# A graph network in one launch: edge lists in three pieces, counts on ScalarE, weights folded and rows measured beside other passes

**Profiler page.** How to read it: one execution, slowest core, us unless ns; L and a number is a source line. 1 busy time by engine, 2 the same in 40 slices (tenths; PEclk the granted TensorE clock), 3 DMA queues, 4 the chain that set the end, 5 groups by cost and what they waited for, 6 DMA issues and landing times. The chain is left out here.

```text
span 5795.7 us, 79483 instructions
## 1 busy us (share of the span) xinstructions
PE 4336.6 (75%) x17851; PEld 2944.8 (51%) x17852; DVE 3370.2 (58%) x8334; ACT 2345.2 (40%) x6701; POOL 2589.7 (45%) x2713
## 2 busy tenths in 40 slices
PE   0795699888869767676769687757777777594899
PEld 0332455555544444444444354535555555594898
DVE  6999666656545544444435575548888888412222
ACT  0454576644432343434431121245555554243333
POOL 0000577777760477777770000047777775003111
PEclk9998899999989898989879798876666666797999
DMA  1001333443351233343351000045555553201110
GB/s 55 0 1 51 108 105 106 102 109 106 106 95 37 88 106 106 105 107 106 105 98 43 16 0 10 21 131 148 149 148 148 148 148 108 73 0 43 35 34 31
DMA packets 222323, 468.63 MB, mean 81 GB/s; under 512 B 67311, under 2 KB 119632, under 8 KB 221838
## 3 DMA queue, kind: packets, MB, share of 16 engines
q0 software_dynamic: 129840, 360.73, 23.2%
q1 hardware_dynamic: 92126, 104.18, 5.6%
HBM read 427.46 MB, written 37.90 MB: 80 GB/s over the span
## 5 line engine op out<-in xcount | busy, mean ns | idle before, releaser
L916 POOL DMA_INDIRECT sum_rows<-z_rows,row_of x1760 | 1667.3, 947 | 785.4 <-issue 336.3
L1541 POOL DMA_INDIRECT ge_rows<-h_rows,row x832 | 810.6, 974 | 1043.1 <-POOLq L857 789.9
L969 PE MATMUL banks<-sum_rows,sum_place 128*128 128x257 f32 x1760 | 570.0, 441 | 495.0 <-DMA sum_rows<-z_rows,row_of 312.5
L196 PE MATMUL bank<-to_chunk,to_slot 128*128 128x440 f32 x1568 | 667.2, 540 | 120.1 <-ACT to_slot L189 100.3
L945 ACT ACTIVATE sum_place<-iota_row,local_key 128x128 f32<-128x128 f32 x1760 | 536.2, 387 | 489.2 <-PE bank L969 489.2
L969 PEld LDWEIGHTS banks<-sum_rows,sum_place 128*128 128x128 f32 x1760 | 335.5, 208 | 783.0 <-DMA sum_rows<-z_rows,row_of 398.3
L933 DVE TENSOR_TENSOR A<-banks,A 128x257 f32 x880 | 374.7, 426 | 543.4 <-PE banks L969 431.2
L1598 PE MATMUL bank<-ge_rows,ge_place 128*128 128x264 f32 x1664 | 654.0, 552 | 4.0 <-DVE acc L1805 2.3
L969 PE MATMUL bank<-sum_rows,sum_place 128*128 128x257 f32 x1760 | 562.7, 435 | 1.4 <-DVE A L933 0.7
L933 DVE TENSOR_TENSOR A<-bank,A 128x257 f32 x880 | 374.6, 426 | 237.7 <-PE bank L969 137.4
L1598 PEld LDWEIGHTS bank<-ge_rows,ge_place 128*128 128x128 f32 x1664 | 433.3, 278 | 103.7 <-issue 14.2
(11 more groups left out here) (398 smaller groups left out, 6291.8 us busy)
## 6 DMA issues: line engine op xcount, KB each, us to landing
sum_rows<-z_rows,row_of POOLq DMA_INDIRECT x1760, 2.7
ge_key_row<-key_rows SPq DMA_DIRECT2D x52, 512.0 KB
ge_tables<-run_tables SPq DMA_DIRECT2D x416, 32.0 KB
ge_rows<-h_rows,row POOLq DMA_INDIRECT x832
wd<-in_L_ffn_Wd SPq DMA_DIRECT2D x8, 1024.0 KB
ex_rows<-routed_rows SPq DMA_DIRECT2D x56, 130.5 KB, 2.1
h_rows<-ga_new SPq DMA_DIRECT2D x50, 136.0 KB
z_rows<-X SPq DMA_DIRECT2D x2, 3200.0 KB, 10.9
```

Of the source, the lines that this page charges most:

```text
L196: pe.matmul(sort_banks[q][:, 0:PSTEPS], to_slot[:, n // GROUP % LAPS, n % GROUP, :], to_chunk[:, n % GROUP, :], start=(j == 0), stop=(j == ...
L916: pool.indirect_dma_start(out=ring_rows[:, slot, 0:D], out_offset=None, in_=g["z_rows"][layer][:, :], in_offset=bass.IndirectOffsetOnAxis( ...
L969: pe.matmul(sums[k % 4][:, 0:D + 1], place[:, half % SLOTS, k, :], ring_rows[:, n % (QUADS * QUAD), :], start=True, stop=True).then_inc(su ...
L1541: pool.indirect_dma_start(out=rows[:, u % RING, k, :], out_offset=None, in_=h_rows[:, :], in_offset=bass.IndirectOffsetOnAxis(ap=row_of[:, ...
```

**Timings so far.**

| What | Before |
|---|---|
| median of three runs | 5800.92 us |
| the profiled execution's own time | 5797.5 us |
| its span | 5795.7 us |
| granted TensorE clock, mean | 0.862 of full speed |
| PE / PEld busy | 4336.6 us (75%) / 2944.8 us (51%) |
| VectorE busy | 3370.2 us (58%) |
| ScalarE busy | 2345.2 us (40%) |
| GpSimd busy | 2589.7 us (45%) |
| matmul of the sort's placing, line 196 | 1568 records, 667.2 us |
| `to_chunk` of VectorE, line 169 | 784, 394.5 us, 506 ns each, of it 23.9 us idle before |
| ScalarE activation, 128x128 (line 187) and 128x1024 (line 947) | 387 ns and 1148 ns each |

**Reference program.**

```python
def L0_gnn(z):                                   # two layers
    for l in range(2):
        weights = softmax(z @ envW[l] + envb[l])              # [N, 4]
        agg = scatter_mean(z[dst], src)                       # mean of z[dst] over the edges of each src row
        outputs = einsum('nd,kdo->nko', concat([agg, z]), W[l]) + z[:, None, :]
        z = relu(einsum('nk,nko->no', weights, outputs))
    return z
def L0_ffn(x):                                   # 8 heads, 64 slices
    w = softmax(((x @ W_x + b_x) per head @ W_slice + b_slice) / clip(temperature, 0.1, 5.0))
    slices = sums of x @ W_fx + b_fx over the rows, weighted by w; attention among the 64 slices of a head
    return (the slices spread back by w) @ W_out + b_out
x = x + L0_gnn(norm(x))
x = x + L0_ffn(norm(x))
x = x + L1_gnn(norm(x))                          # attention over the edges, 8 heads of 32; h = x @ W, scores h . a_src, h . a_dst
x = x + L1_ffn(norm(x))                          # eight experts, one chosen for each row
```

**Modification.** The edge lists, before one transfer of 127 partitions and one of the last partition each, come in three: 112 partitions, 15, and the last. Of the first half's 49 bucket counts VectorE keeps 25 and also keeps their masks for the ranking; ScalarE does the other 25, and all 50 of the second half and of `dst`, as sums of signs whose differences give the counts. All these 125 counts stand ahead of ScalarE's first `to_slot`. The ranks of the second half begin at column 60, every sixth column, in place of 204 and every third. The folding of the slice weights moves into the sorting block, ahead of the placing loop, with its scaling on ScalarE. The statistics for the second norm are taken tile by tile in the last mixture pass, those for the third in the pass that spreads the slices back. The graph attention's weight is folded at the end of the slice loop and goes through DRAM; GpSimd clears the sums. In the slice loop ScalarE copies the turned tile `zT` of the next tile before it takes the exponent of this one.

```diff
@@ -253,7 +261,8 @@
         def _(sp):
             for q, a in enumerate((g["src"], g["dst"])):
                 sp.wait_ge(const_made, q + 1)
-                sp.dma_start(keys[q][0:P - 1, :], a[0:(P - 1) * COLS].rearrange("(p j) -> p j", j=COLS)).then_inc(edges_loaded, 16)
+                for low, high in ((0, SPREAD), (SPREAD, P - 1)):
+                    sp.dma_start(keys[q][low:high, :], a[low * COLS:high * COLS].rearrange("(p j) -> p j", j=COLS)).then_inc(edges_loaded, 16)
                 sp.dma_start(keys[q][P - 1:P, 0:EREST], a[(P - 1) * COLS:E].rearrange("(p j) -> p j", p=1)).then_inc(edges_loaded, 16)
             sp.dma_start(X[:, 0:NFULL, :], g["x"][0:NFULL * P, :].rearrange("(t p) d -> p t d", p=P)).then_inc(x_loaded, 16)
...
                 ch.link(dve.tensor_copy(bucket[q][:, :], bucket_i[:, :]))
+            ch.link(dve.tensor_scalar(less_half[:, :], iota_row[:, 0:NT], -1.0, 0.5, ALU.mult, ALU.add))
+            dve.sem_inc(buckets_ready, 1)
...
-            def count_part(q, b):
-                wait_from(dve, counted[q], b - 1)
-                dve.tensor_scalar(mask[:, b % 2, :], bucket[0][:, q * PCOLS:(q + 1) * PCOLS], iota_row[:, b:b + 1], 0.0, ALU.is_equal, ALU.add,
-                                  accum_out=count[:, q, b:b + 1]).then_inc(counted[q], 1)
-
-            def count_dst(b):
-                wait_from(dve, counted[PARTS], b - 1)
-                dve.tensor_scalar(mask_all[:, b % 2, :], bucket[1][:, :], iota_row[:, b:b + 1], 0.0, ALU.is_equal, ALU.add,
-                                  accum_out=count[:, PARTS, b:b + 1]).then_inc(counted[PARTS], 1)
+            def count_kept(b):
+                dve.tensor_scalar(mask_kept[:, b, :], bucket[0][:, 0:PCOLS], iota_row[:, b:b + 1], 0.0, ALU.is_equal, ALU.add,
+                                  accum_out=count[:, 0, b:b + 1]).then_inc(counted[0], 1)
+
+            def mask_of(q, b):
+                return mask_kept[:, b, :] if q == 0 and b < SHARED else mask[:, b % 2, :]
+
+            def count_between(q, low, high):
+                dve.wait_ge(above_counted[q], NT - low)
+                ch.link(dve.tensor_tensor(count[:, q, low:high], above[:, q, low:high], above[:, q, low + 1:high + 1], ALU.subtract))
+                dve.tensor_scalar(count[:, q, low:high], count[:, q, low:high], 0.5, None, ALU.mult).then_inc(counted[q], 1)
...
-            def rank_bucket(b):
+            def rank_bucket(q, b):
                 ch.wait()
-                ch.step(dve.tensor_tensor_scan(rank_banks[b % 2][:, 0:PCOLS], mask[:, b % 2, :], mask[:, b % 2, :], base[:, b:b + 1], ALU.add, ALU.bypass))
+                ch.step(dve.tensor_tensor_scan(rank_banks[b % 2][:, 0:PCOLS], mask_of(q, b), mask_of(q, b), base[:, b:b + 1], ALU.add, ALU.bypass))
...
             def locate(q):
                 ch.wait()
+                if q == 0:
+                    count_between(1, 0, NT - 1)
+                    count_between(PARTS, 0, NT)
...
+            for b in range(SHARED):
+                count_kept(b)
+            count_between(0, SHARED, NT - 1)
+            first_chunks(0)
+            dve.wait_ge(counted[0], SHARED)
+            folding["vector"](dve)
             for b in range(NT - 1):
-                count_part(0, b)
-            first_chunks(0)
-            for b in range(NT - 1):
-                mask_bucket(0, b)
-                rank_bucket(b)
+                if b >= SHARED:
+                    mask_bucket(0, b)
+                rank_bucket(0, b)
                 take_ranks(0, b)
             locate(0)
...
                     measure_row(dve, j // 7)
                 if j == 7 * NT + 2:
                     shift_rows()
-                if j % FIRST_COUNT == 0 and j < FIRST_COUNT * (NT - 1):
-                    count_part(1, j // FIRST_COUNT)
                 if j == FIRST_RANK - 1:
                     first_chunks(1)
                 b, k = (j - FIRST_RANK) // RANK_EVERY, (j - FIRST_RANK) % RANK_EVERY
                 if 0 <= b < NT - 1:
                     if k == 0:
                         mask_bucket(1, b)
-                    elif k == 1:
-                        rank_bucket(b)
-                    else:
+                    elif k == 2:
+                        rank_bucket(1, b)
+                    elif k == 4:
                         take_ranks(1, b)
-            for b in range(NT):
-                count_dst(b)
             locate(1)
             dst_borders()
             so["unpack"](dve, 0)
 
         @block.scalar
         def _(act):
+            def count_above(q, b, n):
+                wide = COLS if q == PARTS else PCOLS
+                keys_of = bucket[1][:, :] if q == PARTS else bucket[0][:, q * PCOLS:(q + 1) * PCOLS]
+                if n >= 2:
+                    act.wait_ge(signs_made, n - 1)
+                act.activation(signs[:, n % 2, 0:wide], keys_of, ACT.Sign, bias=less_half[:, b:b + 1],
+                               accum_out=above[:, q, b:b + 1]).then_inc(signs_made, 1)
+                act.wait_ge(signs_made, n + 1)
+                act.sem_inc(above_counted[q], 1)
+
+            act.wait_ge(buckets_ready, 1)
+            for n in range(NT - SHARED):
+                count_above(0, SHARED + n, n)
+            for q in range(1, PARTS + 1):
+                for b in range(NT):
+                    count_above(q, b, NT - SHARED + (q - 1) * NT + b)
+            folding["scalar"](act)
...
-                pe.wait_ge(counted[q], NT - 1 if q < PARTS else NT)
+                pe.wait_ge(counted[q], SHARED + 1 if q == 0 else 1)
                 pe.matmul(ps[0][:, 0:NT], ones[:, :], count[:, q, :], start=True, stop=True)
                 pe.matmul(ps[1][:, 0:NT], before[:, :], count[:, q, :], start=True, stop=True).then_inc(totals_ready, 1)
 
             totals(0)
+            folding["tensor"](pe)
             for j in range(PCOLS):
...
+        if last_part:
+            dve.wait_ge(mixed, NT + MIXED_AHEAD)
+            measure_kept(g, dve, NT - 1, measured)
+            dve.wait_ge(measured, NT)
...
         z, u = row(Z, t), slot % 2
+        if last_part and (not isinstance(t, int) or t > 0):
+            dve.wait_ge(mixed, t + MIXED_AHEAD)
+            measure_kept(g, dve, t - 1, measured)
...
+    def sync(sp):
+        sp.dma_start(wx[:, :, :], g["L0_ffn_W_x"].rearrange("(c p) n -> p c n", p=P)).then_inc(loaded, 16)
+        sp.dma_start(ws[:, :], g["L0_ffn_W_slice"]).then_inc(loaded, 16)
+        with nc.allow_non_contiguous_dma(reason="512 numbers"):
+            sp.dma_start(bx[:, :], g["L0_ffn_b_x"].rearrange("(h d) -> d h", h=NH)).then_inc(loaded, 16)
+        sp.dma_start(bs[:, :], g["L0_ffn_b_slice"].rearrange("(a n) -> a n", a=1)).then_inc(loaded, 16)
+        sp.dma_start(tb[:, :], g["L0_ffn_temperature"].rearrange("a h b c -> a (h b c)").broadcast_to([P, NH])).then_inc(loaded, 16)
+
+    def vector(dve):
+        ch = Chain(dve, own)
+        dve.wait_ge(loaded, 80)
+        dve.tensor_copy(bxb[:, :, :], bx[:, :].unsqueeze(2).broadcast_to([DH, NH, P])).then_inc(widened, 1)
+        ch.link(dve.tensor_scalar(tb[:, :], tb[:, :], 0.1, 5.0, ALU.max, ALU.min))
+        dve.reciprocal(tb[:, :], tb[:, :]).then_inc(widened, 1)
+
+    def tensor(pe):
+        pe.wait_ge(loaded, 80)
+        for k in range(2):
+            wait_from(pe, copied, 2 * k)
+            for h in range(NH):
+                mm = pe.transpose(banks[h // 4][0:DH, (h % 4) * P:(h % 4 + 1) * P], wx[:, k, h * DH:(h + 1) * DH], ident[:, :])
+            mm.then_inc(turned, 1)
+        pe.wait_ge(copied, 4)
+        for k in range(2):
+            for h in range(NH):
+                mm = pe.matmul(banks[k][:, h * NG:(h + 1) * NG], wxT[:, k, h, :], ws[:, :], start=True, stop=True)
+            mm.then_inc(multiplied, 1)
+        pe.wait_ge(widened, 1)
+        pe.wait_ge(scaled, 1)
+        for h in range(NH):
+            pe.matmul(banks[0][:, h * NG:(h + 1) * NG], bxb[:, h, :], ws[:, :], start=True, stop=False)
+            mm = pe.matmul(banks[0][:, h * NG:(h + 1) * NG], ones[0:1, :], bs[:, :], start=False, stop=True)
+        mm.then_inc(multiplied, 1)
+
+    def scalar(act):
+        for k in range(2):
+            act.wait_ge(turned, k + 1)
+            for b in range(2):
+                act.copy(wxT[:, k, 4 * b:4 * b + 4, :].rearrange("d h p -> d (h p)"), banks[b][0:DH, :]).then_inc(copied, 1)
+        act.wait_ge(widened, 2)
+        for k, to in enumerate((g["logit_w"][:, 0, :], g["logit_w"][:, 1, :], g["logit_b"][:, :])):
+            act.wait_ge(multiplied, k + 1)
+            for h in range(NH):
+                ins = act.activation(to[:, h * NG:(h + 1) * NG], banks[k % 2][:, h * NG:(h + 1) * NG], ACT.Copy, scale=tb[:, h:h + 1])
+            ins.then_inc(scaled, 1)
+        act.wait_ge(scaled, 3)
...
+            sp.wait_ge(ga_folded, 1)
+            sp.dma_start(g["wall_dram"][:, :, :], wall[:, :, :]).then_inc(ga_loaded, 16)
+            sp.wait_ge(ga_loaded, 96)
+
         def vector(dve):
+            finish_norm(dve)
...
```

(100 more changed lines are left out.)

115 lines of the change are left out of this document (34 added, 81 removed).

**After the run.** New time over old: 0.965, so faster.

| | kernel before | changed kernel |
|---|---|---|
| time, median of 4 runs each on one chip, us | 5801.81 | 5598.91 |
| ratio, with its 95% interval | | 0.965 (0.9638 to 0.9662) |
| profiled execution: its time / its span, us | see above | 5596.51 / 5594.7 |
| mean granted TensorE clock | 0.862 | 0.864 |

A forecast was written before the change was run, and what follows sets the result against it. In four stretches, work ahead of the first product or one wait in a loop sets the time. 100 + 44 + 34 + 36 - 4 = 210 us less, a little off for tails: 5600 us, range 5560 to 5650.

The forecast's parts named there:

- the slice stage: Loop over slice tiles: 36 us less over 50 tiles; the fold and its store add 4 us.
- the two gaps: Last mixture row to first staged tile, and last row spread back to first new row: 44 and 34 us less.
- 9 for tails: Whole kernel: "a little off for tails", between the 210 us sum and the 5600 us forecast.
- the sort: Edge lists, counts and placing loop: earlier start, shorter loop, no `dst` counts behind it; 100 us less together.
- the fold of the next stage's weights: Added work: the fold and its store were to add 4 us.
- The edge lists: Kernel start: 112 partitions over all DMA engines should land by about 10 us, 40 us less.
- Folding of weights: Ahead of the placing loop, beside ScalarE's 126 us of counts: 12 us of folding.
- the first product of the placing loop: Start of placing: near 155 us in place of 187, with VectorE's ranks ready at 130.
- The `dst` counts behind the placing loop: Behind the placing loop: VectorE loses the 50 counts, 47.6 us, all gone from there.
- The placing loop: Loop placing sorted edges, in part bound by TensorE: some 30 us less.
- The slice loop: TensorE's 0.83 us wait a round for `zT` goes, its own work bounds the round: 36 us less.
- strongest way to the slower side: ScalarE's counts at 3 us each: placing would start near 400 us, giving about 5815 us; slower had chance 0.02.

**Why the total was right and its terms were not all.**

The kernel became 203 us faster because work that engines stood behind was moved to where they had been waiting. The largest part is the counts that went from VectorE to ScalarE: with all of them back on VectorE the kernel took 50 us more than the change. With the turned tile copied behind the exponent again it took 45 us more, with the row statistics of the second and third norm back in passes of their own 39, and with the edge lists in one piece again 28. That is 162 of 203 us, if the parts add; each is open by about 12 us, but in the traces of these kernels the stretches concerned grew by about as much: 52.1 us up to the first gather of edge pairs, 48.1 in the slice stage, 41.5 in the two gaps and 31.4 up to that gather. The other 41 weren't run alone. In the trace most of them lie in the two gaps, from the last row of the mixture to the first tile of the slice stage and from the last row spread back to the first new row of the last stage: they lost 45.1 + 35.3 = 80.4 us, and with the statistics in passes of their own they grew by 41.5. What else left them, 39 us, is by the diff the folding of weights, the loads and the clearing; how it divides wasn't tried.

The forecast was 5600 us, by a sum of 210 us less 9 for tails; 5598.91 us was measured. It put the two gaps at 44 and 34 us; they gave 45.1 and 35.3. Its reason, that statistics fit into VectorE's waits for TensorE, held: over 180 us of the mixture loop (3066 to 3246 us before, 2990 to 3170 after) VectorE's busy time rose from 116.1 to 137.5 us, TensorE's stayed at 176.9, and the loop took 178.8 us both times. It put the sort at 100 us and the slice stage at 36 less 4 for the fold of the next stage's weights; they gave 82.3 and 44.8, and 6.3 us came back between them. So the gain came in the stretches that were named and from the waits that were named, but that the total came within 2 us is luck: 18 us too much in the sort, 13 too little in the slice stage, the 6 us that came back and the 9 us taken off nearly cancelled. The sort's 100 us weren't even the sum of its own terms: placing from 155 us in place of 187, a loop 30 us shorter and 47.6 us of counts gone make 110. The steps that were off:

**The edge lists, put at 40 us less because they land at about 10 us: 31.6 us less, touched at 19.58.** The narrow transfer was read rightly: in the kernel before, with 127 partitions, 25 GB/s moved from 3 to 20 us at a DMA share of 0.06, one engine of 16; after the split 267 GB/s moved from 3 to 8 us. What failed was to read VectorE's first touch as the landing of the lists. VectorE can't begin before the end of a block that all engines leave together, and that end comes when SyncE has issued every load. SyncE's issues and ScalarE's first instruction, first of the kernel before, then of the changed one:

```profile
2.65 5.74 SPq L256 DMA_DIRECT2D keys<-in_dst  x1
8.43 15.57 SPq L257 DMA_DIRECT2D keys<-in_dst  x1
...
24.52 26.10 SPq L260 DMA_DIRECT2D X<-in_x  x1
...
51.12 1.28 ACT L187 ACT_TABLE_LOAD   x1 [51.12 <-PEq L224]
```

```profile
4.57 14.46 SPq L269 DMA_DIRECT2D X<-in_x  x1
19.54 1.93 SPq L1069 DMA_DIRECT2D wx<-in_L_ffn_W_x  x1
...
19.54 1.28 ACT L452 ACT_TABLE_LOAD   x1 [19.54 <-PEq L232]
```

The issue of the last piece of `X` ends at 50.62 us before and at 19.03 after, and VectorE starts 0.54 and 0.55 us later, at 51.16 and 19.58, right after ScalarE, which needs no list for its table load; with the lists in one piece again that issue ends at 50.77 and VectorE starts at 51.31. Before, it begins only at 24.52, behind two issues of the slow lists held for 5.74 and 15.57 us, and is then held itself; after, it begins at 4.57 and is held 14.46 us behind the 6 MB of `X`. That the issue sets VectorE's start is read from these traces; issuing the last piece of `X` elsewhere was not tried, and when the lists landed isn't shown.

**Folding of weights, put at 12 us on ScalarE, and the first product of the placing loop, put at 155 us: 23 us and 170.24.** The counts that stand ahead of them were sized rightly (126 us estimated; they ran from 22.6 to 143.7, so 121). The folding runs from 143.85 to 166.5. ScalarE's own work in it is 7.4 us; four times it stands for TensorE's small products, 2.01 + 3.83 + 1.60 + 7.88 = 15.3 us. No row was given for the forecast's 12 us, and these waits were left out of it. So the start came 15 us late: about 10 by the lists and 11 by the folding, less 5 by the counts. VectorE, done with its own ranks at 136 us, first stands 7.35 us for the `dst` counts, which placing doesn't need, and then 22.20 us. With those 50 counts moved into the loop, placing started at 140.84 us and the kernel took 28 us less than the change: ahead of the loop they had delayed its start by 29.4 us, inside it they cost less than 1 us.

**The `dst` counts behind the placing loop, put at all 47.6 us gone: 26.3 us gained there.** In the kernel before, TensorE stood 42.20 us for them behind the loop, so that much of the 47.6 was exposed:

```profile
560.28 0.67 PE L434 MATMUL banks<-count,ones 128*128 128x50 f32 x2 [42.20 <-DVE mask_all L339]
```

Taken away, they uncovered what had run beside them: ScalarE's 24.66 us of normalising and the store of the rows. From the loop's end to the first gather of edge pairs 51.7 us passed before and 25.4 after, 17.58 of them VectorE's wait at the block's end. With the rows normalised inside the loop that wait fell to 0.34 us, and the kernel took 15 us less than the change (12.0 us at that gather).

**The placing loop, put at 30 us less: 39.6.** Windows of the loop, before and then after (columns: stretch, us, busy time of PE, PEld, DVE, ACT, POOL, PE's granted clock, DMA share, GB/s):

```profile
340.00:490.00 150.00, 132.50 (x302) 48.57 (x301) 149.43 (x323) 65.84 (x164) 0.00 (x0) 1.00 0.00 1
```

```profile
215.00:430.00 215.00, 215.00 (x584) 110.84 (x583) 214.93 (x482) 129.88 (x323) 0.00 (x0) 1.00 0.00 1
```

Before, VectorE was busy all the time and TensorE 132.50 of 150 us, 88%, at the same clock of 1.00. By that share the loop could fall from 331.5 to 331.5 x 132.50 / 150 = 292.8 us (an estimate) before TensorE's own work bounds it, and it fell to 291.9, with TensorE busy in all of it. VectorE is busy for 214.93 of 215 us as well, so the window doesn't say which of the two sets the pace now. The trace of the kernel before thus showed how far the loop could fall; 30 was a guess below it.

**The slice loop, put at 36 us by a wait of 0.83 us a round: 46 us.** With the old order alone put back the kernel took 45 us more than the change, and the wait behind the exponent returned at 0.83 to 0.91 us a round. The round gained 0.96 us over 48 rounds: the wait, and 0.1 us by which products that don't wait are shorter (1.88 against 1.98 us). A window of the changed loop, with the columns as above:

```profile
3180.00:3380.00 200.00, 194.90 (x823) 129.26 (x822) 180.14 (x323) 69.11 (x139) 0.00 (x0) 1.00 0.00 0
```

TensorE is busy 194.90 of 200 us, so its own work bounds the round, as forecast; the term was too small because 36 us over 50 tiles is 0.72 us a round, below the wait of 0.83 instead of at it.

The forecast's strongest way to the slower side, counts of 3 us each on ScalarE, didn't come: a count took 0.84 us for a half width and 1.16 us for a full one. (Its price of about 5815 us was rough too: with placing from 400 us the forecast's own terms give about 5827.)

Of the 6.3 us that came back between the first gather of edge pairs and the last row of the mixture, 4.6 lie behind ScalarE's first copy of a row in the gather stage (614.1 us before, 533.5 after). That stretch took 2630.9 us before and 2635.5 in the changed kernel's trace, but 2630.7 to 2632.5 in the five kernels that leave it as changed: with the lists in one piece, with the old order in the slice loop, with the counts back on VectorE, with the rows normalised early, and with the `dst` counts in the loop. So most of the 4.6 us differs from one execution to the next and is no cost of the change; the other 1.7 us stay open.

**What to carry to other kernels.**

When counts or other side work move to an idle engine, place them by what needs them: 50 counts that nothing in the loop read delayed its start by 29 us when they stood ahead of it and cost less than 1 us inside it. Before taking work off the end of a stage, look at what runs beside it on the other engines: of 47.6 us of counts removed only 26 were gained, because ScalarE's normalising and a store became the end. And in a loop with two engines waiting for each other, an instruction whose input is ready should stand ahead of one whose input is not: one such swap on ScalarE was worth 45 us here.

**What the runs showed of the hardware.**

- An issue of a transfer on SyncE isn't always short: behind other transfers single issues took 5.74, 15.57 and 26.10 us before, 14.46 after, where others took 0.2 to 0.5 us. While the last one was held, SyncE didn't reach the block's end, and ScalarE and VectorE stood there until 51.12 and 51.16 us before, 19.54 and 19.58 after.
- Lists of 127 partitions moved at 25 GB/s; split into 112 and 15, with the head of `X` behind them, 267 GB/s moved from 3 to 8 us. The Trainium skill, "DMA: Bandwidth & Descriptors", section "Why a DMA increments its semaphore by 16 and not by 1", says that the number of engines is the largest up to 16 that divides the slowest dimension of both sides, and names 127 partitions as one engine's work; the traces agree, with 25 GB/s in the kernel before and 24 in the one with the lists in one piece, both at a DMA share of 0.06 from 3 to 20 us.
- A count on ScalarE is two instructions: the sign, 621 ns for 392 columns and 948 ns for 784, and the reading of its accumulator, 186 ns. The Trainium skill, "ScalarE: Activation LUTs", section "What ACT_TABLE_LOAD costs", gives 280 ns and 0.833 ns a column for an activation with a bias per partition, which would be an estimate of 607 and 933 ns; the trace agrees within 3%.
